# Transformer layer on 8 cores: x turned by the host, the layer norm applied behind two products and in place for the others

## The diff under test

The host lays x out as `xt`, 16 tiles of features by tokens, which land in `xnt` as they are: 128 features by 32 chunks by 128 tokens. There are no transposes and no copies. TensorE multiplies the raw x with V and `law`; a column of ones in `law` gives each token's sum, ScalarE squares x, VectorE sums the squares over the chunks, and a small matmul sums them over partitions. Column sums of the weights come from matmuls with a matrix of ones. VectorE then adds the negative mean times the column sum and multiplies with the reciprocal deviation. For the fills, the mean is taken off in place in `xnt`: tiles 0 to 11 by GpSimd, 12 to 15 by VectorE in the prologue steps. The reciprocal deviation is put on each fill's result by VectorE, from a row that goes through HBM. ScalarE adds the bias of the gate in an activation of its own. Fills of the prologue alternate K and Q, weight blocks are loaded in halves into three slots, sparsemax moves to later steps, and a query chunk has four buffers instead of five.

```diff
-FILLS = [("K", 0, b) for b in range(4)] + [("Q", 0, b) for b in range(4)]
+FILLS = [("K", 0, 0), ("Q", 0, 0), ("K", 0, 1), ("Q", 0, 1), ("K", 0, 2), ("K", 0, 3), ("Q", 0, 2), ("Q", 0, 3)]
...
+ROPE_MU, ROPE_EV, ROPE_DO, ROPE_SQ = at_step(ROPES, 1), at_step(ROPES, 2), at_step(ROPES, 3), at_step(ROPES, 6)
+ROPE_PT, ROPE_NM, ROPE_MX = at_step(ROPES, 7), at_step(ROPES, 9, 3), at_step(ROPES, 10, 3)
...
+CEN_AT = {9: (12, 13), 17: (14, 15)}
+NPC = 12
...
-    xb = nc.dram_tensor("xb", [SEQ, DM], F32, kind="ExternalInput").ap()
+    xt = nc.dram_tensor("xt", [NT, 128, DM], F32, kind="ExternalInput").ap()
...
+        wslot = [b16(4352 * i, 2176) for i in range(3)]
...
-                e.dma_start(out=xs[t % 3], in_=xb[128 * t:128 * t + 128, :]).then_inc(s_x[t % 3], 16)
+                e.dma_start(out=xnt[:, 4096 * t:4096 * t + 4096], in_=xt[t]).then_inc(s_x[t], 16)
...
+            def centre(t):
+                e.wait_ge(s_mr[t % 2], 16 * (t // 2 + 1))
+                e.wait_ge(s_sqx, 4 * t + 4)
+                x3 = xn4[:, t]
+                e.tensor_tensor(x3, x3, mrt[t % 2].unsqueeze(1).to_broadcast([128, 32, 128]), ALU.add).then_inc(s_cp, 1)
+
+            for k in range(4):
+                x_load(k)
+                wv_load(k)
+                if k >= 1:
+                    e.wait_ge(s_x[k - 1], 16)
+            e.dma_start(out=law3.rearrange("p fc c -> p (fc c)"), in_=law).then_inc(s_law, 16)
+            for t in range(4, NT):
+                e.wait_ge(s_x[t - 4] if t < 8 else s_x[t - 5], 16)
                 x_load(t)
-                if t < 5:
-                    wv_load(t - 1)
-
-            e.wait_ge(s_tr, 4 * NT)
-            e.dma_start(out=law3.rearrange("p fc c -> p (fc c)"), in_=law).then_inc(s_law, 16)
+                if t == 9:
+                    e.wait_ge(s_csa, 1)
+                    e.dma_start(out=c_id[:], in_=i128).then_inc(s_id, 16)
+                    e.dma_start(out=c_m32[:], in_=m32).then_inc(s_m32, 16)
+                if t >= 9:
+                    centre(t - 9)
+            for t in range(NT - 9, 10):
+                centre(t)
 
             e.wait_ge(s_v, NT)
+            e.dma_start(out=wslot[0][:, 0:2048], in_=wblk[0][:, 0:2048]).then_inc(s_w[0], 16)
+            e.dma_start(out=wslot[1][:, 0:2048], in_=wblk[0][:, 2048:4096]).then_inc(s_w[1], 16)
+            e.dma_start(out=wslot[2][:, 0:2048], in_=wblk[1][:, 0:2048]).then_inc(s_w[2], 16)
+            e.dma_start(out=wtmp, in_=wblk[1][:, 2048:4096]).then_inc(s_w[3], 16)
             e.dma_start(out=c_cos, in_=cosf).then_inc(s_cs, 16)
             e.dma_start(out=c_sin, in_=ssin).then_inc(s_cs, 16)
-            e.dma_start(out=wslot[1], in_=wblk[1]).then_inc(s_w[1], 16)
+            for t in range(10, NPC):
+                centre(t)
...
+                e.wait_ge(s_nm, t + 1)
+                e.dma_start(out=mrow[t].unsqueeze(1), in_=nm[:, t:t + 1]).then_inc(s_mw, 16)
+                e.wait_ge(s_rt, t + 1)
+                if t >= 1:
+                    e.wait_ge(s_rw, 16 * t)
+                e.dma_start(out=rrow[t].unsqueeze(1), in_=rt[:, t:t + 1]).then_inc(s_rw, 16)
+                e.wait_ge(s_mw, 16 * (t + 1))
+                if t < NPC:
+                    if t >= 2:
+                        e.wait_ge(s_cp, t - 1)
+                    e.dma_start(out=mrt[t % 2], in_=mrow[t].unsqueeze(0).partition_broadcast(128)).then_inc(s_mr[t % 2], 16)
+                if t == NPC:
+                    e.wait_ge(s_acc, NT)
+                    row_load(0)
+            e.wait_ge(s_lg, NT)
+            e.dma_start(out=mrow3, in_=mrow[12:16].rearrange("t c -> (t c)").unsqueeze(0).partition_broadcast(128)
+                        ).then_inc(s_m3, 16)
+            e.wait_ge(s_rw, 16 * NT)
             e.wait_ge(s_vadd, NT)
-            for u in range(2):
-                e.dma_start(out=xo[u], in_=xr[u]).then_inc(s_xl[u], 16)
+            row_load(1)
...
+            def reduce_x(t):
+                e.drain()
+                for j in range(4):
+                    e.wait_ge(s_sqx, 4 * t + j + 1)
+                    e.reduce_sum(parx[:, 128 * j:128 * j + 128], sq[j % 2].rearrange("p (fc c) -> p c fc", c=128),
+                                 axis=AX).then_inc(s_red, 1)
+                e.drain()
+                if t >= 2:
+                    e.wait_ge(s_ss, t - 1)
+                e.reduce_sum(acc[t % 2], parx.rearrange("p (j c) -> p c j", c=128), axis=AX).then_inc(s_acc, 1)
+            def stats_x(t):
+                pl, pv = bank[t % 2], bank[4 + t % 4]
+                e.wait_ge(s_lg, t + 1)
+                e.wait_ge(s_ss, t + 1)
+                e.tensor_scalar(nm[:, t:t + 1], pl[:, 136:137], -1.0 / DM, None, ALU.mult).then_inc(s_nm, 1)
+                e.tensor_scalar(nv[:, t:t + 1], bank[t % 2][:, 140:141], 1.0 / DM, None, ALU.mult)
+                e.drain()
+                e.scalar_tensor_tensor(out=nv[:, t:t + 1], in0=nm[:, t:t + 1], scalar=nm[:, t:t + 1], in1=nv[:, t:t + 1],
+                                       op0=ALU.mult, op1=ALU.subtract)
+                e.drain()
+                e.tensor_scalar(nv[:, t:t + 1], nv[:, t:t + 1], 0.0, None, ALU.min).then_inc(s_var, 1)
                 if t == 0:
+                    e.wait_ge(s_csc, 1)
+                    e.wait_ge(s_bv, 32)
+                e.scalar_tensor_tensor(out=pv[:], in0=csv, scalar=nm[:, t:t + 1], in1=pv[:], op0=ALU.mult, op1=ALU.add)
+                e.scalar_tensor_tensor(out=htok[:, 128 * t:128 * t + 128], in0=csa[:, 0:128], scalar=nm[:, t:t + 1],
+                                       in1=pl[:, 0:128], op0=ALU.mult, op1=ALU.add)
+                e.scalar_tensor_tensor(out=z3[:, t, :], in0=csa[:, 128:136], scalar=nm[:, t:t + 1], in1=pl[:, 128:136],
+                                       op0=ALU.mult, op1=ALU.add).then_inc(s_lev, 1)
                 e.wait_ge(s_sd, t + 1)
+                e.reciprocal(rt[:, t:t + 1], sd[:, t:t + 1]).then_inc(s_rt, 1)
+                e.drain()
+                e.scalar_tensor_tensor(out=vt4[:, t, :, 0:128], in0=pv[:].rearrange("p (k c) -> p k c", c=128),
+                                       scalar=rt[:, t:t + 1], in1=bvrow.rearrange("p (k c) -> p k c", c=128),
+                                       op0=ALU.mult, op1=ALU.add).then_inc(s_vadd, 1)
+                e.scalar_tensor_tensor(out=z3[:, t, :], in0=z3[:, t, :], scalar=rt[:, t:t + 1], in1=c_br[:],
+                                       op0=ALU.mult, op1=ALU.add)
...
+            stats_x(0)
+            reduce_x(4)
+            stats_x(1)
+            stats_x(2)
+            reduce_x(5)
+            stats_x(3)
+            for t in range(4, NT):
+                if t + 2 < NT:
+                    reduce_x(t + 2)
+                stats_x(t)
 
...
+            def scale_fill(f):
+
                 e.wait_ge(s_fill, f + 1)
-                if g >= 1:
-                    e.wait_ge(s_y, g)
-                e.tensor_scalar(ubuf, bank[5 + f % 2][:], c_bb[:, h:h + 1], None, ALU.add).then_inc(s_fev[f % 2], 1)
+                e.wait_ge(s_rr[f % 2], 16 * (f // 2 + 1))
+                if f in ROPE_OF and ROPE_OF[f] >= 1:
+                    e.wait_ge(s_qr, ROPE_OF[f])
+                if f in ROPE_OF:
+                    gates = sum(1 for g in GATES if g < f)
+                    if gates:
+                        e.wait_ge(s_y, gates)
+                else:
+                    e.wait_ge(s_qr, sum(1 for r in ROPES if r < f))
+                    if f != GATES[0]:
+                        e.wait_ge(s_y, GATES.index(f))
+                e.tensor_tensor(ubuf, bank[5 + f % 2][:], rbuf[f % 2], ALU.mult).then_inc(s_fev[f % 2], 1)
...
-                if st == 0:
+                if st == 22:
                     sparse_first()
-                if st in range(2, 42, 5):
+                if st in range(24, 56, 4):
                     sparse_turn()
-                if st == 44:
+                if st == 54:
                     sparse_end()
+                for r in ROPE_MU.get(st, ()):
+                    scale_fill(ROPES[r])
                 for g in GATE_U.get(st, ()):
-                    gate_u(g)
+                    scale_fill(GATES[g])
+                for t in CEN_AT.get(st, ()):
+                    if t == 12:
+                        e.wait_ge(s_m3, 16)
+                    x3 = xn4[:, t]
+                    m3 = mrow3[:, 128 * (t - 12):128 * (t - 12) + 128]
+                    e.tensor_tensor(x3, x3, m3.unsqueeze(1).to_broadcast([128, 32, 128]), ALU.add).then_inc(s_cd, 1)
...
+            def squares(t):
+                e.wait_ge(s_x[t], 16)
+                for j in range(4):
+                    k = 4 * t + j
+                    if k >= 2:
+                        e.wait_ge(s_red, k - 1)
+                    e.activation(sq[j % 2], xnt[:, 4096 * t + 1024 * j:4096 * t + 1024 * j + 1024], AF.Square,
+                                 bias=0.0, scale=1.0).then_inc(s_sqx, 1)
...
```

(160 more changed lines are left out.)

229 lines of the change are left out of this document (120 added, 109 removed).

## The computation

```
xn = (x - mean(x)) / sqrt(var(x) + 1e-5)          # x: (4, 2048, 4096), f32
q, k, v = xn@wq + bq, xn@wk + bk, xn@wv + bv      # 32 query heads, 8 key/value heads of 128
q, k = rope(q), rope(k)
s = softmax(q k^T / sqrt(128)) v
w = sparsemax(xn @ W_router.T + b_router)         # 8 experts
f = xn @ W_base.T + b_base + sum_e w_e (xn @ lora_A_e) @ lora_B_e    # rank 16
out = x + s * silu(f)
```

## Where the time went without the edit

| | |
|---|---|
| Median of 3 runs | 1695.46 us (1694.76 to 1697.08) |
| Profiled execution, span of the slowest core | 1692.7 us |
| Spans of the 8 cores | 1690.3 to 1692.7 us |
| TensorE busy | 1647.1 us, 97% |
| VectorE busy | 689.8 us, 41% |
| ScalarE busy | 892.6 us, 53% |
| GpSimd busy | 87.1 us, 5% |
| DMA, GB/s in the first five of 40 slices | 149, 159, 107, 94, 110 |
| Chain that ended last, TensorE's share | 92% |

### Profiler output for the unedited kernel

How to read it: one execution, slowest core, us unless ns; L and a number is a source line. 1 busy time by engine, 2 the same in 40 slices (tenths; PEclk the granted TensorE clock), 3 DMA queues, 4 the chain that set the end, 5 groups by cost and what they waited for, 6 DMA issues and landing times.

```text
span 1692.7 us, 35001 instructions; the slowest of 8 cores (1690.3 to 1692.7 us)
## 1 busy us (share of the span) xinstructions
PE 1647.1 (97%) x11808; PEld 924.9 (55%) x11808; DVE 689.8 (41%) x1836; ACT 892.6 (53%) x1333; POOL 87.1 (5%) x193
## 2 busy tenths in 40 slices
PE   2899999999999999999999999999999999999998
PEld 2755754555555555555555555555555555555555
DVE  4688265242443333333524242424424242424242
ACT  2344014554556565644556565544556565656566
POOL 1000000000000000000000000000000000000000
PEclk9999999999999999999999999999999999999999
DMA  9965612222222222222222323232232222232311
GB/s 149 159 107 94 110 25 38 61 55 51 48 58 58 58 58 58 58 51 52 56 58 48 69 47 65 52 80 46 49 61 55 61 55 61 55 61 55 61 33 45
DMA packets 62923, 106.62 MB, mean 63 GB/s; under 512 B 38688, under 2 KB 38688, under 8 KB 55456
## 3 DMA queue, kind: packets, MB, share of 16 engines
q0 software_dynamic: 8784, 62.13, 22.4%
q1 hardware_dynamic: 53968, 42.24, 9.1%
HBM read 141.32 MB, written 16.78 MB: 93 GB/s over the span
## 4 chain that ended last, share of the span: by engine, by line
PE 92%; DMA 4%; DVE 2%; issue 1%; DVEq 0%; POOL 0%; ACT 0%; ACTq 0%; POOLq 0%
PE pb L626 31%; PE pb L622 27%; PE pb L638 14%; PE pb L654 13%; PE pb L563 5%; DMA ar<-wvp 2%; PE pb L601 2%; DMA ar<-xb 2%; PE pb L554 1%; DVE ar L311 0%; DVE ar L422 0%; DVE part L425 0%; DVE ar L366 0%; DVE ar L399 0%; ACT ar L511 0%
## 5 line engine op out<-in xcount | busy, mean ns | idle before, releaser
L511 ACT ACTIVATE ar<-pb,cneg 128x512 bf16<-128x512 f32 x1024 | 701.4, 687 | 585.3 <-PE pb L654 578.7
L626 PE MATMUL pb<-xnt,ar 128*128 128x512 bf16 x2560 | 636.8, 379 | 0.0
L622 PE MATMUL pb<-xnt,ar 128*128 128x512 bf16 x2048 | 527.3, 379 | 0.0
L638 PEld LDWEIGHTS pb<-vt,ar 128*128 128x128 bf16 x4096 | 301.1, 98 | 202.3 <-issue 1.3
L654 PE MATMUL pb<-ar 128*128 128x512 bf16 x1024 | 388.0, 379 | 0.5 <-ACT ar L511 0.5
L626 PEld LDWEIGHTS pb<-xnt,ar 128*128 128x128 bf16 x2560 | 249.9, 98 | 248.4
L638 PE MATMUL pb<-vt,ar 128*128 128x129 bf16 x4096 | 378.5, 220 | 0.4 <-ACT ar L511 0.4
L622 PEld LDWEIGHTS pb<-xnt,ar 128*128 128x128 bf16 x2048 | 200.4, 98 | 191.7
L563 PE MATMUL pb<-ar,xnt 128*128 128x128 bf16 (+1 forms) x896 | 118.9, 295 | 12.8 <-DMA ar<-wvp 8.7
L422 DVE STREAM_TRANSPOSE ar<-ar 128x512 bf16<-128x512 bf16 x80 | 56.9, 711 | 156.7 <-ACT ar L533 156.2
L375 DVE RECIPROCAL rz<-pb 128x2 f32<-128x2 f32 x128 | 15.2, 160 | 255.8 <-PE pb L638 255.8
(11 more groups left out here) (68 smaller groups left out, 671.2 us busy)
## 6 DMA issues: line engine op xcount, KB each, us to landing
ar<-wblk POOLq DMA_DIRECT2D x36, 1056.0 KB, 10.6
ar<-xb POOLq DMA_DIRECT2D x16, 1024.0 KB, 11.0
ar<-xr SPq DMA_DIRECT2D x64, 256.0 KB, 2.7
out<-ar SPq DMA_DIRECT2D x64, 256.0 KB, 2.0
ar<-wvp POOLq DMA_DIRECT2D x4, 1024.0 KB, 29.7
ar<-law POOLq DMA_DIRECT2D x1, 1088.0 KB, 9.8
ar<-ar SPq DMA_TRANSPOSE x64, 2.7
ar<-cosf POOLq DMA_DIRECT2D x1, 512.0 KB, 15.9
```

What stands on the lines that cost most here:

```text
L511: e.activation(exps[n % 4], bank[n % 3][:], AF.Exp, bias=cneg[:, u % 8:u % 8 + 1], scale=RSC).then_inc(s_exp, 1)
L622: mm = e.matmul(ps[:], wt[:, 128 * j:128 * j + 128], xn4[:, b, j, :] if j < 32 else hwT[:, 512 * b:512 * b + 512], start=j == 0, stop=j == 32)
L626: mm = e.matmul(ps[:], wt[:, 128 * j:128 * j + 128], xn4[:, b, j, :], start=j == 0, stop=j == 31)
L638: mm = e.matmul(bank[3 + k // 2][:, 256 * (k % 2):256 * (k % 2) + 129], exps[m % 4][:, 128 * k:128 * k + 128], vt4[:, i, u // 16, 0:129], ...
```

## Timing with the edit

Run time went up by 25.5%.

The kernel before took 1695.78 us (median of 5 runs, 1694.76 to 1697.08). The changed kernel took 2124.57 and 2134.1 us, 1.2553 times the time before (95% interval 1.2521 to 1.2585): some 430 us slower. Three further executions of it, 2356.99 to 2402.54 us, are left out, since the cores of one die show a lower granted clock in them (0.77 to 0.79 instead of 0.90).

What follows compares the result with a forecast made beforehand. TensorE was taken to bound the kernel almost end to end; fills would start 23 us earlier, but VectorE's 75 us behind fill 0 would put attention near 275 us instead of 272, giving 1698 us, range 1678 to 1720.

Steps and rivals of the forecast that it cites:

- the way of the means and deviations through HBM: Ahead of attention: the prediction's sum has no term for it.
- Fills can start near 191 us: Prologue, after V and token products on TensorE: fills start 23 us earlier than the 214 us before.
- VectorE's work per tile: First stage: four reductions of 1024 at about 1.2 us, one of 512, corrections about 3.5 us; near 9 us, about TensorE's pace.
- GpSimd's centring: Ahead of attention: the prediction gives GpSimd's centring no time; it counts only four centrings on VectorE, 4.5 us each.
- About 69 us of VectorE work before the first softmax, with waits 75: Behind fill 0, near 199 us: sparse weights, four centrings, seven scalings, rotary and norm steps; 75 us with waits for ScalarE.
- a gain of TensorE would be turned into a VectorE wait: Prologue: TensorE waits in order for weights and norms, so attention starts near 275 us instead of 272 despite earlier fills.
- Steady heads have slack for the added work: Behind the start of attention: VectorE and ScalarE have slack for the added scaling and gate activation; no size given.

## Review

### Why the prediction was wrong

**The main cause was not in the sum.** The kernel was forecast at 1698 us and took 2124.57, against 1695.78 before. The prediction added matmuls, reductions and scalings, and put the way of the means and deviations through HBM at nothing, without a reason. That step failed, and it is most of the loss: each tile's 128 means and 128 reciprocal deviations are stored from one column, one value of 4 bytes per partition. With the 32 stores left out, the first exponential of attention moved from 698.5 to 371.4 us, 327.1 of the 419.9 us lost ahead of attention, and the kernel took 1797.49 us. With the same bytes stored in runs of 128 bytes it took 1832.24 us. With half of the stores it took 1919.79 us, and the chain of stores and row loads went from 36.0 to 20.2 us per tile. In the kernel before, added stores of 128 single values that nothing reads took 13.5 to 20.4 us, side by side or 512 bytes apart, and the same 512 bytes as one run 1.5 us at best.

The Trainium skill bears on this: "DMA: Bandwidth & Descriptors", section "Rules for kernel authors", says that a transfer whose last dimension isn't contiguous becomes one descriptor per element, and its section "Specifications" that transfers under 512 B are done as read-modify-write. The slow form here is the one with single elements, and the trace has 144 packets of 4 bytes for one store of 128 values, which agrees with the first. Runs of 128 bytes are also under 512 B and yet won back 299 us, so for this kernel the number of pieces mattered more than that limit.

**The stores act twice.** They are a serial chain: the sync queue waits for the landing of each store of means before it asks for the row, and centrings, loads of x and fills stand behind the row. And they slow the loads that run beside them: six added stores of single values that nobody read delayed the first stage of the kernel before by 32 us and its first exponential by 30. In the changed kernel the first weight loads, 512 KB each, took 25.4 to 63.8 us to land beside such stores, against a median of 11.1 us for the same loads without the stores. Issuing all loads of x ahead of the centrings won only 42 us, so the order of GpSimd's queue was a smaller matter.

**"Fills can start near 191 us" failed also without the stores.** The fills are the first work of TensorE behind the projections. They started at 218.9 us before the change (the prediction read 214), at 279.5 us in the changed kernel with the stores left out, and at 227.5 us with GpSimd's centrings cut to one chunk in 32 as well (timelines of TensorE, in this order):

```profile
218.88 3.40 PE L626 MATMUL pb<-xnt,ar 128*128 128x512 bf16 x15
279.51 17.43 PE L806 MATMUL pb<-xnt,ar 128*128 128x512 bf16 x80
227.50 17.77 PE L806 MATMUL pb<-xnt,ar 128*128 128x512 bf16 x80
```

Two terms were wrong. VectorE's work per tile was put at 9 us, with 1.2 us for a reduction of 1024, scaled from 686 ns for 512 bf16 values with a unit step. Over f32 values in steps of 128 it takes 1.91 us, 2.8 us more per tile of four, and VectorE needs 11.5 us per tile even without stores and long centrings. And GpSimd's centring was counted as free because it is off TensorE's path. It lasts 8.0 us, and a VectorE instruction with two tensor operands in SBUF that meets it waits for its end: one with one element per partition took 3653 ns on the mean instead of 235. With the centrings cut short the first exponential came 48.0 us earlier. The Trainium skill's "Trainium Architecture — The Big Picture", section "What this means for kernel authors", calls the port that VectorE and GpSimd share an exclusive lock and not a split of bandwidth; the trace agrees, with ends at 140.47 and 140.45 us.

**"About 69 us of VectorE work before the first softmax, with waits 75": work right, waits not.** From 280 us to attention VectorE was busy 69.5 us, with the stores left out. But from the first fill to attention it is 92 us. The waits of VectorE that the trace names in it are short, 5.3 us for TensorE and 6.0 for ScalarE; the rest lies in small gaps between its instructions, and no run isolates it. Of the claim that a gain of TensorE would be turned into a VectorE wait, one half holds: TensorE, busy 58.4 of 59.7 us in this stretch before, is busy 67.5 of 91.9 us in it, and waits 24.3 us in all for VectorE's sums of the norm bound. The other half fails, as there was no gain to turn. Even without stores and long centrings the fills start 8.6 us later than before and take 36 us longer, and the kernel is at 1.0322 times the time before.

**"Steady heads have slack for the added work" held nearly.** From the first exponential to the end it takes 1424.5 us instead of 1414.1, and 1424.6 us with the stores left out. What these 10.4 us are was not isolated.

The ledger, by first exponential, in the order in which things were taken out: 278.6 us before; plus 44.8 us for the slower reductions and the longer prologue, not separated further (323.4); plus 48.0 us for GpSimd's centrings (371.4); plus 327.1 us for the stores (698.5); and 10.4 us behind it, 430.3 us in all. A small load may have a part in the 44.8 us: VectorE's first correction waits 7.0 us (with the stores left out) for 8 KB of biases, which are asked for at 40 us and land at 80, beside the loads of x and weights. The terms can hide each other: with the stores in place the tiny instruction takes 25.4 us in all instead of some 55, and no run cut the centrings short there.

### What to carry to other kernels

Before a value per partition is sent through HBM, count the pieces and not the bytes: turn the column into rows on the chip first, and never let a queue wait for such a store once per tile. When work is moved to an idle engine, ask which port it shares; here a GpSimd instruction of 8 us held up, to its end, VectorE's instructions with two tensor operands in SBUF, and even a small copy from SBUF to SBUF (3242 ns on the mean instead of 180); sums and instructions with one of two operands in PSUM ran beside it. In a page, a stretch in which all engines idle and the DMA engines are "busy" at a few GB/s can come from a slow transfer in a chain, as it did here, and the line to read is then the one in the chain of waits, not the largest group.

### What the runs showed that was not expected

- A store of 128 values of 4 bytes is 8 per DMA engine if spread evenly over 16: 18 to 21 us for most stores with one in flight and 25 to 46 us with two is some 2 us per value (an estimate from these times). That an engine handles them one after another isn't seen, and the trace speaks for another place: of the stores issued at 370.8 and 372.2 us in the changed kernel, all packets of 4 bytes in the trace (304) start between 376.9 and 377.5 us and last 9 ns each, and the landing of the first is reported at 396.4 us. So the wait lies behind these packets, up to the report of landing, and what fills it stays open.
- Packets of loads wait with them. Durations of the packets of 8192 bytes on the core profiled, from the trace, by stretch of 10 us:

```
kernel before,    40 to 50 us: mean  0.76 us, longest  1.86 us (209 packets)
changed kernel,   20 to 30 us: mean  0.79 us, longest  2.01 us (202 packets), no such store yet
changed kernel, 150 to 160 us: mean 12.06 us, longest 13.71 us (15 packets)
changed kernel, 180 to 190 us: mean 15.64 us, longest 17.88 us (16 packets)
```

- With TensorE waiting most of the time, the granted clock fell to 0.5 to 0.6 of full speed, so its lower level of 1.2 GHz for much of the stretch, and the few matmuls that came ran at that: 631 ns at the median for a fill's matmul of 512 columns before 640 us, against 379 before. That is a consequence here; most of it is paid inside a wait.
- A sum over 1024 f32 values in steps of 128 takes 1.91 us and over 512 of them 1.04 us, against 0.69 us for 512 bf16 values with a unit step. Whether the type, the step or the 128 short sums cost it was not tried.
